# Two heads per score product, rotary rows swapped by DMA, and a new order of the attention groups

**Profile.** How to read it: one execution, slowest core, us unless ns; L and a number is a source line. 1 busy time by engine, 2 the same in 40 slices (tenths; PEclk the granted TensorE clock), 3 DMA queues, 4 the chain that set the end, 5 groups by cost and what they waited for, 6 DMA issues and landing times.

```text
span 387.4 us, 18843 instructions
## 1 busy us (share of the span) xinstructions
PE 366.0 (94%) x8005; PEld 266.4 (69%) x8005; DVE 311.8 (80%) x749; ACT 247.8 (64%) x513; POOL 230.4 (59%) x179
## 2 busy tenths in 40 slices
PE   7899998999999999999999999999999899999995
PEld 3788888864765655665665665665666589888884
DVE  2677777778989969878788698698678997988886
ACT  4468888766796586586585684783877554433442
POOL 9245777757967369769769679589999500000000
PEclk9999999999999999999999999999999999999999
DMA  7491000030011101201102102001100000000000
GB/s 270 177 394 67 0 0 0 0 108 2 3 56 30 29 0 45 63 0 54 54 0 63 45 0 81 27 0 27 27 4 2 3 3 2 2 28 27 0 27 27
DMA packets 6133, 16.91 MB, mean 44 GB/s; under 512 B 992, under 2 KB 2528, under 8 KB 5728
## 3 DMA queue, kind: packets, MB, share of 16 engines
q1 hardware_dynamic: 5696, 16.45, 12.3%
q10 hardware_dynamic: 416, 0.16, 0.2%
HBM read 15.57 MB, written 1.05 MB: 43 GB/s over the span
## 4 chain that ended last, share of the span: by engine, by line
PE 36%; POOL 26%; issue 18%; DVE 14%; ACT 4%; POOLq 0%; DVEq 0%; ACTq 0%
POOL arena L1356 11%; POOL w_hi L1363 5%; PE ps_s L437 5%; PE ps_o L437 4%; PE ps_s L419 3%; PE ps_s L421 3%; PE ps_qk L419 3%; PE ps_s L420 3%; PE ps_qk L421 3%; PE ps_qk L420 3%; POOL raw_qk L1365 2%; POOL w_lo L1367 2%; PE ps_s L430 2%; PE ps_o L430 2%; POOL raw_o L1365 2%
## 5 line engine op out<-in xcount | busy, mean ns | idle before, releaser
L1356 POOL TENSOR_TENSOR arena<-arena 128x1024 f32<-128x1024 f32 x32 | 75.6, 2366 | 42.4 <-DVE arena L1039 42.3
L826 ACT COPY k_bd<-arena 32x1024 f32<-32x1024 f32 x64 | 66.8, 1044 | 5.9 <-POOL arena L1356 4.9
L1035 DVE TENSOR_TENSOR arena<-ps_qk,tab 128x1024 f32<-128x1024 f32 x32 | 38.9, 1216 | 26.1 <-PE ps_qk L421 26.0
L850 ACT COPY p_bd<-turned 32x512 f32<-32x512 f32 x64 | 39.4, 616 | 22.8 <-DVE turned L1068 21.7
L419 PE MATMUL ps_qk<-hs_hi,w_lo 128*128 128x512 f16 (+2 forms) x132 | 48.9, 374 | 0.4 <-DVE hs_lo L1126 0.3
L421 PE MATMUL ps_qk<-hs_hi,w_hi 128*128 128x512 f16 (+2 forms) x132 | 48.9, 373 | 0.0
L420 PE MATMUL ps_qk<-hs_lo,w_hi 128*128 128x512 f16 (+2 forms) x132 | 48.9, 373 | 0.0
L419 PE MATMUL ps_o<-w_hi,hs_lo 128*128 128x256 f16 x128 | 34.9, 273 | 0.7 <-ACT v_s L843 0.7
L419 PE MATMUL ps_s<-o_hi,w_lo 128*128 (+1 forms) x128 | 34.9, 273 | 0.3 <-DVE arena L1249 0.3
L420 PE MATMUL ps_s<-o_lo,w_hi 128*128 (+1 forms) x128 | 34.9, 273 | 0.0
L421 PE MATMUL ps_s<-o_hi,w_hi 128*128 (+1 forms) x128 | 34.9, 273 | 0.0
(11 more groups left out here) (179 smaller groups left out, 1028.6 us busy)
## 6 DMA issues: line engine op xcount, KB each, us to landing
raw_qk<-w_qk_dram SPq DMA_DIRECT2D x6, 512.0 KB, 3.4
arena<-w_first_dram SPq DMA_DIRECT2D x1, 2520.0 KB, 9.3
arena<-w_first_dram SPq DMA_DIRECT2D x1, 2100.0 KB, 13.9
raw_v<-w_v_dram SPq DMA_DIRECT2D x7, 256.0 KB, 2.6
raw_o<-w_o_dram SPq DMA_DIRECT2D x7, 256.0 KB, 2.6
w_gru<-w_conv_dram SPq DMA_DIRECT2D x1, 1024.0 KB, 4.7
xT<-x_t_dram SPq DMA_DIRECT2D x1, 896.0 KB, 8.7
w_gru<-w_ih_dram SPq DMA_DIRECT2D x1, 768.0 KB, 4.5
```

What stands on the lines that cost most here:

```text
L826: last = nc.scalar.copy(k_bd[rows, :, half * BH:(half + 1) * BH, h, :], k_s[rows, :, half * BH:(half + 1) * BH, :])
L850: last = nc.scalar.copy(p_bd[part, half, :, STEPS * (b % 2):STEPS * (b % 2 + 1)], turned[part, half, :, :])
L1035: nc.vector.tensor_tensor(into[:, 0].rearrange("p a b t -> p (a b) t"), src.rearrange("p a b t -> p (a b) t"), over(cos, 2 * BH), ALU.mult)
L1356: nc.gpsimd.tensor_tensor(into, both[:, 0], both[:, 1], ALU.add).then_inc(qk_rotated, 1)
```

**Timings so far.**

| | before |
|---|---|
| median time | 389.77 us |
| profiled execution, its own time | 389.5 us |
| its span in the profile | 387.4 us |
| TensorE busy | 366.0 us (94%) |
| VectorE busy | 311.8 us (80%) |
| ScalarE busy | 247.8 us (64%) |
| GpSimd busy | 230.4 us (59%) |
| load of 512 KB of key and query weights, issue to landing | 3.4 us (median) |
| granted TensorE clock | 1.0 of full speed |

**Task.**

```python
def attention(h, Wq, Wk, Wv, Wo, bo):              # h: [B=32, L=32, 256]
    q, k, v = (heads(h @ W.T) for W in (Wq, Wk, Wv))    # [B, 32, L, 64]
    q, k = (x * cos + rotate_half(x) * sin for x in (q, k))  # rotate_half: [-x2, x1]
    s = einsum('bhqd,bhkd->bhqk', q, k) / 8
    a = softmax(where(causal, s, -inf))
    return merge(einsum('bhqk,bhkd->bhqd', a, v)) @ Wo.T + bo
x = x + attention(gru(cond, x), Wq, Wk, Wv, Wo, bo)
x = x + experts(causal_depthwise_conv(x, cond) + b)     # top 2 of 8
```

**Change tried.** Two of the four 32-row blocks of a query or key part now belong to one head pair, so that a score product takes all 64 dimensions of two heads: 64 columns, no accumulation over two parts, and `k_bd` has half the columns. The sine products' rows 0 to 63 and 64 to 127 change places by two DMAs of 64 rows. The float16 heads of the later weights are made by ScalarE, not GpSimd, the query and key weights in two pieces. TensorE attends to the first half of g+1 inside the projections of g+2; ScalarE's, VectorE's and GpSimd's orders change with it. The convolution's block-diagonal weights get a tile of their own, filled by DMAs where GpSimd and VectorE copied.

```diff
 # sync engine
+            def swap(j, half, pair):
+                sp.wait_ge(qk_sines, j * 4 + (2 * half + pair + 1))
+                for into, of in ((0, P // 2), (P // 2, 0)):
+                    sp.dma_start(swapped[into:into + P // 2, pair, :], prods[of:of + P // 2, pair, 1, :])\
+                        .then_inc(qk_swapped[pair], 16)
...
 # TensorE
-                    for part in range(2):
+                    for hp in range(HP):
                         for b in range(TILE_B):
                             seq = half * BH + tile * TILE_B + b
-                            mm = pe.matmul(ps_s[STEPS * b:STEPS * (b + 1), half, tile * P:(tile + 1) * P],
-                                           q_s[:, part, seq, :], k_bd[:, part, seq, :, :],
-                                           start=(part == 0), stop=(part == 1), skip_group_check=True)
+                            at = tile * P + hp * PAIR
+                            mm = pe.matmul(ps_s[STEPS * b:STEPS * (b + 1), half, at:at + PAIR],
+                                           q_s[:, hp, seq, :], k_bd[:, hp, seq, :, :], start=True, stop=True,
+                                           skip_group_check=True)
...
             def group(g):
 
-                attend(g, 0)
+                attend(g, 1)
                 score(g + 1, 0)
-                attend(g, 1)
-                pe.wait_ge(qk_products, g * 4 + 8)
                 project_o(g, HALF_FIRST)
                 score(g + 1, 1)
-                pe.wait_ge(qk_w_ready, g + 1)
-                pe.wait_ge(x2_updated, g * 4 + 8)
                 project_qk(g + 2, 0)
                 pe.wait_ge(v_w_ready, g + 1)
                 project_v(g + 1)
-                project_qk(g + 2, 1)
+                project_qk(g + 2, 1, range(1))
+                attend(g + 1, 0)
+                project_qk(g + 2, 1, range(1, 2))
...
 # ScalarE
-            def spread_k(j, half, heads):
+            def spread_k(j, half):
 
                 act.wait_ge(qk_rotated, j * 4 + (2 * half + 1))
-                for h in heads:
-                    rows = slice(HALF * h, HALF * (h + 1))
-                    last = nc.scalar.copy(k_bd[rows, :, half * BH:(half + 1) * BH, h, :],
+                for block in range(PER_GROUP):
+                    rows = slice(HALF * block, HALF * (block + 1))
+                    last = nc.scalar.copy(k_bd[rows, :, half * BH:(half + 1) * BH, block % 2, :],
                                           k_s[rows, :, half * BH:(half + 1) * BH, :])
...
+            def head_qk(j, pair):
+                act.wait_ge(qk_loaded, (j - 1) * 16)
+                act.wait_ge(qk_projected, j * 4 + (pair - 1))
+                nc.scalar.activation(qk_half(w_hi, QK_AT, pair), qk_half(raw_qk, 0, pair), ACT.Copy, scale=SPLIT).then_inc(w_headed, 1)
...
             def group(g):
-                spread_k(g + 1, 1, early)
+                head_o(g, 0)
+                head_o(g, 1)
+                head_qk(g + 2, 0)
+                spread_k(g + 1, 0)
                 head_o(g, 2)
                 head_o(g, 3)
+                spread_k(g + 1, 1)
                 exponent(g + 1, 0)
-                spread_k(g + 1, 1, late)
+                head_qk(g + 2, 1)
+                head_v(g)
+                head_w_o(g, WO_AT)
                 spread_p(g + 1, 0)
                 exponent(g + 1, 1)
-                for n in range(TILES // 2):
-                    take_v(g + 1, range(n, n + 1))
-                    spread_p(g + 1, 1, range(n, n + 1))
-                spread_k(g + 2, 0, range(PER_GROUP))
-                head_o(g + 1, 0)
-                head_o(g + 1, 1)
+                take_v(g + 1)
+                spread_p(g + 1, 1)
...
 # VectorE
-                nc.vector.tensor_tensor(into[:, 0].rearrange("p a b t -> p (a b) t"), src.rearrange("p a b t -> p (a b) t"),
-                                        over(cos, 2 * BH), ALU.mult)
-                nc.vector.tensor_tensor(into[:, 1, 0], src[:, 1], over(neg, BH), ALU.mult)
-
-                nc.vector.tensor_tensor(into[:, 1, 1], src[:, 0], over(sin, BH), ALU.mult)\
-                    .then_inc(qk_products, 1)
+                nc.vector.tensor_tensor(into[:, 1], src, over(sin, 2 * BH), ALU.mult).then_inc(qk_sines, 1)
+                nc.vector.tensor_tensor(into[:, 0], src, over(cos, 2 * BH), ALU.mult).then_inc(qk_products, 1)
...
             def group(g):
-                softmax_front(g + 1, 0)
+                tail_o(g, 0)
+                tail_o(g, 1)
+                rotate(g + 1, 1, 1)
                 tail_o(g, 2)
                 tail_o(g, 3)
-                normalize(g + 1, 0)
+                softmax_front(g + 1, 0)
                 dve.wait_ge(x2_updated, g * 4 + 4)
                 for n in range(4):
                     add_o(g, n, HALF_FIRST)
-                turn_probs(g + 1, 0)
+                softmax_back(g + 1, 0)
                 softmax_front(g + 1, 1)
                 rotate(g + 2, 0, 0)
                 softmax_back(g + 1, 1)
                 rotate(g + 2, 0, 1)
                 rotate(g + 2, 1, 0)
-                rotate(g + 2, 1, 1)
-                tail_o(g + 1, 0)
-                tail_o(g + 1, 1)
...
 # GpSimd
+            def group(g, order, last=False):
+                add_products(g + 1, 0, 1)
+                split_qk(0, order + 1)
+                add_products(g + 1, 1, 0)
+                add_products(g + 1, 1, 1)
+                split_qk(1, order + 2)
+                split_all(raw_v, V_AT, order + 3, v_w_ready)
+                split_all(raw_o, WO_AT, order + 4, o_w_ready)
+                if last:
+                    split_conv(0)
+                add_products(g + 2, 0, 0)
```

More of the change, by code:

```diff
@@ L100 @@
 KEEP_C = 4
-ROT = 6
+ROT = 4
 TAB_MASK = ROT * STEPS
@@ L155, in block_kernel @@
         conv_bs = sb("conv_bs", [P, KC])
-        k_bd = sb("k_bd", [P, 2, BATCH, PER_GROUP, STEPS])
+        k_bd = sb("k_bd", [P, HP, BATCH, 2, STEPS])
+        conv_bd = sb("conv_bd", [P, CH_GROUPS, CB, STEPS, 2], F16)
         v_s = sb("v_s", [P, TILES, VW])
@@ L197, in block_kernel @@
         y_hi, y_lo = o_hi, o_lo
-        hid_hi = sb("hid_hi", [P, 2, QT], F16)
-        hid_lo = sb("hid_lo", [P, 2, QT], F16)
+        hid_hi, hid_lo = (k_bd[:, n, :, :, :].rearrange("p b e t -> p (b e t)").bitcast(F16)[:, 0:2 * QT]
+                          .rearrange("p (u c) -> p u c", u=2) for n in range(2))
         logits = sb("logits", [P, TILES, EXPERTS])
@@ L215, in qk_w, with qk_half @@
             return w[:, a:a + DIM]
+        def qk_half(w, at, pair):
+            return w[:, at:at + QK_COLS].rearrange("p (k n c) -> p k n c", k=KC, n=2)[:, :, pair, :]
         def v_w(w, k):
@@ L307, in block_kernel @@
         qk_projected = sem("qk_projected")
+        qk_sines = sem("qk_sines")
         qk_products = sem("qk_products")
+        qk_swapped = [sem(f"qk_swapped{pair}") for pair in range(2)]
         qk_rotated = sem("qk_rotated")
@@ L332, in block_kernel @@
         conv_w_split = sem("conv_w_split")
-        conv_bd_dve = sem("conv_bd_dve")
-        conv_bd_pool = sem("conv_bd_pool")
+        conv_zeroed = sem("conv_zeroed")
+        conv_spread = [sem(f"conv_spread{m}") for m in range(KC)]
         x_turned = sem("x_turned")
@@ L400, in _, with spread_conv @@
-            load(raw_v, w_v, GROUPS - 2, v_loaded)
-            sp.wait_ge(o_w_ready, GROUPS - 1)
-            load(raw_o, w_o, GROUPS - 2, o_loaded)
+            def swap(j, half, pair):
[3 more added lines that the diff above has]
+                        .then_inc(qk_swapped[pair], 16)
+            def spread_conv(m):
+                for c in range(CB):
+                    rows, groups = slice(STEPS * c, STEPS * (c + 1)), slice(m * STEPS, (m + 1) * STEPS)
+                    sp.dma_start(conv_bd[rows, groups, c], conv_w[rows, groups]).then_inc(conv_spread[m], 16)
@@ new lines, in group @@
+            def group(g, more):
+                swap(g + 1, 1, 0)
+                swap(g + 1, 1, 1)
+                if more:
+                    sp.wait_ge(qk_w_ready, 2 * g + 2)
+                    load(raw_qk, w_qk, g + 1, qk_loaded)
+                sp.wait_ge(v_w_ready, g + 1)
+                load(raw_v, w_v, g + 1, v_loaded)
+                sp.wait_ge(o_w_ready, g + 2)
+                load(raw_o, w_o, g + 1, o_loaded)
+                swap(g + 2, 0, 0)
+                swap(g + 2, 0, 1)
@@ new lines, in _ @@
+            sp.wait_ge(update_gates, STEPS)
+            sp.dma_start(conv_raw, w_conv[:, 0:STEPS]).then_inc(conv_loaded, 16)
+            for half in range(2):
+                for pair in range(2):
+                    swap(0, half, pair)
+            swap(1, 0, 0)
+            swap(1, 0, 1)
+            with sp.Fori(0, GROUPS - 3) as g:
+                group(g, True)
+            group(GROUPS - 3, False)
+            swap(GROUPS - 1, 1, 0)
+            swap(GROUPS - 1, 1, 1)
+            sp.wait_ge(conv_zeroed, 1)
@@ L403, in _ @@
+            sp.wait_ge(conv_w_split, 1)
```

(179 more changed lines are left out.)

38 lines of the change are left out of this document (8 added, 30 removed).

**Effect.** Run time went up by 3.6%.

The changed kernel takes 404.18 us (median of 4 runs, 402.62 to 405.8), the kernel before 389.91 us: ratio 1.0361, 95% interval 1.0327 to 1.0395. It is slower by 14 us, outside the forecast range. The profiled execution of the changed kernel took 403.17 us, with a span of 401.1 us against 387.4.

The account below looks back on a forecast made before the run. TensorE was taken to pace the looped groups: 25.6 us plus a 2.2 us stop gives 27.8, almost the old period. With about 1 us more at the start and perhaps 1 less at the end: 388.8 us, range 383 to 397.

Parts of the forecast that it names:

- a wait of about 1 us for the first swaps: At the start, ahead of the looped groups: TensorE was to wait about 1 us for the first exchanges of rows.
- worth perhaps 1 us: At the end: VectorE loses its copy of 3.47 us, a gain of perhaps 1 us; the last score's wait is shorter.
- the looped groups: Per looped group: scores of 1.1 to 1.2 us save 1.6 us, TensorE stops about 2.2 us for ScalarE, period 27.8 us.
- Wrong rival: Looped groups: weight loads set the score's pace, scores keep 3.9 us, 1.5 us more per group, about 399 us; slower 0.37.

**Why the prediction was wrong.**

**The main cause.** The change put a DMA of 3.7 us, the exchange of rows, into a chain that runs one half after the other ahead of the looped groups and again behind them. TensorE, left waiting there, also ran in part at the lower of its two clocks. The stage ahead of the groups lost 8.8 us and the one behind them 4.7. With the exchange of rows left out, the kernel took 396.8 us in place of 404.2; with the exchange kept and TensorE's idle time filled with products of zeros, 399.2; with both, 391.8, against 389.9 before the change. So of 14.3 us leaving out the swaps gives back 7.4, keeping the clock up 5.0, both together 12.3, and just under 2 stay. Part of the swaps' 7.4 is itself clock: without them it stood at 1.00 at the end.

**The step that failed first: "a wait of about 1 us for the first swaps".** The forecast priced one short stop ahead of the groups. But the product tile has a single buffer for the keys, so sine products, swap, sum and the next half's sine products form a round. Before the change that round was hidden under the projections: VectorE's cosine products of the keys' first half started at 85.96 us, those of the second at 91.32, 5.4 us later, and what they waited for was TensorE:

```profile
85.96 1.22 DVE L1035 TENSOR_TENSOR arena<-ps_qk,tab 128x1024 f32<-128x1024 f32 x1 [0.80 <-PE ps_qk L421]
...
91.32 1.22 DVE L1035 TENSOR_TENSOR arena<-ps_qk,tab 128x1024 f32<-128x1024 f32 x1 [0.44 <-PE ps_qk L421]
```

After it the round takes 8.14 and 8.19 us, because the swap adds 3.7 to 3.8 us between product and sum, and 0.5 us more to issue it; TensorE stops 2.71 us for these products ahead of the groups. Without swaps the round is back at 5.3 and 5.2 us. The stage from the GRU's end to group 2's second score went from 68.9 to 77.7 us, 8.8 us more where 1 was forecast; leaving out all swaps gave back 5.1 of them. With the swaps of group 0 alone left out the kernel took 398.8 us, 5.4 less. No run gave the products a second buffer, so that the buffer closes the round is read from the chain of waits.

**Left out: the clock.** The forecast priced every stop by its length and gave the clock no term. In the changed kernel the granted clock fell to 0.57 to 0.69 in three stretches between 96 and 132 us, and to 0.51 to 0.64 from 300 to 308 us, each time after TensorE had idled. Products of 512 columns started 0.43 us apart at the lowered clock and 0.215 us apart elsewhere, so these are the levels of 1.2 and 2.4 GHz; a value between them is a stretch that holds both. TensorE in the changed kernel at either level:

```profile
128.95 0.63 PE L459 MATMUL ps_qk<-o_hi,w_hi 128*128 128x512 f16 x1
129.38 0.63 PE L457 MATMUL ps_qk<-o_hi,w_lo 128*128 128x512 f16 x1
...
163.16 0.38 PE L459 MATMUL ps_qk<-hs_hi,w_hi 128*128 128x512 f16 x1
163.37 0.38 PE L457 MATMUL ps_qk<-hs_hi,w_lo 128*128 128x512 f16 x1
```

The Trainium skill, "TensorE: Matmul & The Clock Gate", part 1, describes these two levels and gives 426.7 and 215.7 ns for such products; the trace agrees. Filling the idle time made the kernel 5.0 us faster without any useful work.

**Wrong in sign: the end, "worth perhaps 1 us".** The forecast was that VectorE's copy of 3.47 us leaves the path and that the last score waits less; its priced terms come to about 389.4 us, and the 0.6 us down to 388.8 had no price of their own. The copy did leave the path. But the last score's wait grew from 0.16 to 2.87 us. In the last group only half of the output projection, 2.6 us, stands between the two scores, where a looped group has 5.2. The key copies for the second score cannot start until that half's sum is done, and the chain of waits of the changed kernel shows what that sum waits for:

```profile
280.37 0.34 SPq L392
...
281.29 4.20 DMA w_gru<-arena
...
285.62 2.36 POOL arena L1405
...
288.07 1.24 DVE arena L1093
...
289.85 3.72 DMA w_gru<-arena
...
293.70 2.37 POOL arena L1405
...
297.16 1.04 ACT k_bd L870
...
300.33 0.64 ACT w_hi L883
```

The first swap of the last group is issued behind a weight load on the same queue (L392 at 280.37), two swaps follow each other through the one product buffer, and ScalarE makes the head of the values' weights only after the last key copy (300.33). TensorE's weight loads stop for 3.36 us and then 1.95 us, its products for 2.87 and 1.71, and the values' projection runs at half clock. The end lost 4.7 us; without swaps it lost 1.2.

**Right: the looped groups.** The forecast was scores of 1.1 to 1.2 us, a stop of about 2.2 us for ScalarE, and a period of 27.8 us per group. Measured were 1.10 us, 1.6 to 2.1 us (1.8 on average) and 27.78 us. The saving of four groups' scores, 15.6 - 8.8 = 6.8 us or 1.7 per group, went into that stop. Without swaps the stop is 2.1 us; with half of ScalarE's key copies ahead of that score also left out, it is gone, the period falls to 26.3 us and the kernel takes 383.9 us.

**Wrong rival.** The strongest way to a slower kernel was said to be weight loads that hold the scores at 3.9 us per group. They did not: 64 products of 64 columns took 1.10 us, of 128 columns 1.96. The time of that rival, 399 us, came nearer to the result than the forecast, for another reason.

**What stays open.** The last 1.9 us. The kernel with neither swaps nor lowered clock still has 1.3 us more at the start and 1.2 more at the end than before, and 0.4 less in the middle. At the end the traces say where it lies: without swaps TensorE's products stop there for 5.9 us in all (1.51 and 1.53 for ScalarE's key copies, 1.91 for the values' weights, 0.90 for the last outputs), against 3.0 before; 2.9 us more, less the 1.7 that the two shorter scores save, is 1.2. The zeros only filled these stops. So ScalarE's new order is the likely cause, and at the start, where the same kernel stops for its copies too, it is only argued. No run took away the stops at the ends: moving ScalarE's two heads ahead of the last copies gave 402.8 us against 404.2, with overlapping runs. That the gains of swaps and clock add so closely is in part chance, because the zeros stood in other places in the two kernels and the clock fell in other places.

**What to carry to other kernels.**

Price a new transfer where the pipeline fills and drains, not only in its steady state: list each round that a single buffer closes, and add the transfer to every round, not to the first alone. When an operation on the pacing engine gets shorter, the next queue in line has to give the time as well: here ScalarE's nearly 6 us of heads and copies between two of TensorE's products took back all of the 1.7 us that a group's scores had saved. Count a stop of TensorE twice where it may lower the clock, once for its length and once for the products behind it.

**What the runs showed of the hardware.**

- A swap is two DMAs of 64 rows of 4 KB (256 KB each), from on-chip memory to on-chip memory, issued one behind the other; each took 3.7 us from issue to landing (median over the 64 transfers), more than the 3.3 us of a 512 KB load from device memory in the same kernel. The Trainium skill, "DMA: Bandwidth & Descriptors", anatomy of one DMA, fits 2.0 us plus bytes at 436 GB/s for another issuing path; an estimate by that page is 2.6 us for one DMA of 256 KB and 3.2 us for the 512 KB of both, and the measured time decides.
- Products of zeros can hold the clock: with them, and without swaps, the stretches from 112 to 128 us stood at 1.00 where the kernel without them had 0.70, 0.50 and 0.94 from 116 us on. In the kernel that kept the swaps two stretches still fell to 0.78 and 0.80.
- A stop of 1.6 to 2.1 us in every group left the clock at 1.00 in most groups, but not always: in the kernel without swaps one group's stop of 2.10 us lay in a stretch with a granted clock of 0.80, the next stretch had 0.78, and that group took 29.5 us in place of 27.8. One group of 29.5 us also stands in the profiled executions without the swaps of group 0 and with ScalarE's heads first. That fits the wide spread of the changed kernel's runs, 402.6 to 405.8, against 399.0 to 399.6 with the idle time filled.
- Float32 products of 128 rows in 32-column tiles follow the moving columns: 1.96 us for 64 records of 128 columns, 1.10 for 64 columns, with the same number of weight loads.
